# Scores of each head's last sixteen queries on the other diagonal of 32x32 squares, issued alternately with the small product with V

## The diff under test

The helper `few_row(j)` gives the partitions of head `j` in the shared tile of the last queries: 96, 64, 32, 0 for the heads 0 to 3, where it was 0, 32, 64, 96. The scores of the last queries thus use the squares (row band j, column band 3 - j), where they used (j, j), as the small product with V does before and after. The bias rows, the small transposes and the copy of the transposed tile follow the new places. The small product with V and the scores of the last queries are issued alternately, head by head, where all four of the first came before all four of the second.

```diff
+        def few_row(j):
+            return 32 * (HG - 1 - j)
...
-                g.dma_start(negbias[32 * j:32 * j + L - 128, :, HG, :],
+                g.dma_start(negbias[few_row(j):few_row(j) + L - 128, :, HG, :],
                             bscr[128:L, j:j + HG + 1:HG, :]).then_inc(S["bias_in"], 16)
...
                         v.tensor_copy(pt[t % 2][:, 0:HG, 128:L], psTL.rearrange("p (h q) -> p h q", h=HG)
-                                      [:, :, 0:L - 128]).then_inc(S["pt_d"], 1)
+                                      [:, ::-1, 0:L - 128]).then_inc(S["pt_d"], 1)
...
+                    def few_score(t, j):
+                        p, v, hg = t // 4, t // 2 % 2, t % 2
+                        return mmul(psS[HG][few_row(j):few_row(j) + 32],
+                                    q_sb[p % 2][32 * j:32 * j + 32, hg, L * v + 128:L * v + 160],
+                                    k_sb[p % 2][32 * j:32 * j + 32, hg, L * v:L * v + L])
+
                     def few_scores(t):
-                        p, v, hg = t // 4, t // 2 % 2, t % 2
                         for j in range(HG):
-                            last = mmul(psS[HG][32 * j:32 * j + 32],
-                                        q_sb[p % 2][32 * j:32 * j + 32, hg, L * v + 128:L * v + 160],
-                                        k_sb[p % 2][32 * j:32 * j + 32, hg, L * v:L * v + L])
+                            last = few_score(t, j)
                         return last
...
                     def few_transposes(t):
                         for j in range(HG):
-                            last = mmul(psTR[32 * j:32 * j + 32, 128:L], rest[t % 4][32 * j:32 * j + 32, HG],
-                                        eye[32 * j:32 * j + 32, 32 * j:32 * j + L - 128])
+                            at = few_row(j)
+                            last = mmul(psTR[32 * j:32 * j + 32, 128:L], rest[t % 4][at:at + 32, HG],
+                                        eye[at:at + 32, at:at + L - 128])
                         last.then_inc(S["prest"], 1)
...
-                    def attend_few(t):
+                    def attend_few(t, j):
                         at = t % NT
                         p, v, hg = at // 4, at // 2 % 2, at % 2
-                        for j in range(HG):
-                            few = slice(32 * j, 32 * j + 32)
-                            last = mmul(psO[32 * j:32 * j + 32], v_sb[p % 2][few, C + HD * hg:C + HD * hg + HD],
-                                        pt[t % 2][few, HG, :], start=False, stop=True)
-                        last.then_inc(S["av"], 1)
+                        few = slice(32 * j, 32 * j + 32)
+                        done = mmul(psO[32 * j:32 * j + 32], v_sb[p % 2][few, C + HD * hg:C + HD * hg + HD],
+                                    pt[t % 2][few, HG, :], start=False, stop=True)
+                        if j == HG - 1:
+                            done.then_inc(S["av"], 1)
...
                         few_transposes(t)
-                        if not (head and t == 0):
-                            attend_few(t - 1)
-                        if not (last and t + 4 >= NT):
-                            few_scores(t + 4)
+                        attended = not (head and t == 0)
+                        scored = not (last and t + 4 >= NT)
+                        for j in range(HG):
+                            if attended:
+                                attend_few(t - 1, j)
+                            if scored:
+                                few_score(t + 4, j)
```

More of the change, by code:

```diff
@@ L1345, in strip @@
                         attend(NT - 1)
-                        attend_few(NT - 1)
+                        for j in range(HG):
+                            attend_few(NT - 1, j)
                         pe.wait_ge(S["z_done"], n * NU)
```

## The computation

```python
# x: (8, 256, 96, 96); 8 heads of 32 channels; windows of 12x12, so L = 144 tokens
qkv = (win @ qkv_w.T + qkv_b).reshape(-1, L, 3, HEADS, HD).transpose(2, 0, 3, 1, 4)
q, k, v = (qkv[0], qkv[1], qkv[2])
attn = jnp.einsum('bhld,bhmd->bhlm', q, k) * SCALE
bias = rpb_table[REL_IDX].reshape(L, L, HEADS).transpose(2, 0, 1)
attn = jax.nn.softmax(attn + bias[None], axis=-1)
out = jnp.einsum('bhlm,bhmd->bhld', attn, v).transpose(0, 2, 1, 3).reshape(-1, L, C)
out = out @ proj_w.T + proj_b
```

## Baseline

| | |
|---|---|
| time, median of 3 runs | 8108.19 us (8096.44 to 8109.67) |
| time of the profiled execution | 8108.67 us |
| its span | 8107.0 us, 244968 instructions |
| TensorE matmul busy | 7526.3 us (93%) |
| TensorE weight load busy | 5508.5 us (68%) |
| VectorE busy | 5176.4 us (64%) |
| ScalarE busy | 5363.0 us (66%) |
| GpSimd busy | 2786.5 us (34%) |
| chain that ended last | PE 91%; DMA 4%; DVE 2%; issue 2%; ACT 1% |
| mean granted TensorE clock | 0.967 of full speed |

### Profiler output for the unedited kernel

How to read it: one execution, slowest core, us unless ns; L and a number is a source line. 1 busy time by engine, 2 the same in 40 slices (tenths; PEclk the granted TensorE clock), 3 DMA queues, 4 the chain that set the end, 5 groups by cost and what they waited for, 6 DMA issues and landing times.

```text
span 8107.0 us, 244968 instructions
## 1 busy us (share of the span) xinstructions
PE 7526.3 (93%) x82482; PEld 5508.5 (68%) x82482; DVE 5176.4 (64%) x19138; ACT 5363.0 (66%) x17484; POOL 2786.5 (34%) x3673
## 2 busy tenths in 40 slices
PE   9999999999999999999999999999999999999910
PEld 8998666766676666766676667666776667666710
DVE  4555678468755886478746785687648864787410
ACT  5554787558864886488747785587648864887544
POOL 1111444224432443144323443244324431444200
PEclk9999999999999999999999999999999999999965
DMA  7553000120003000300021101201031003000199
GB/s 125 96 106 77 26 23 23 43 81 31 23 18 99 30 31 20 97 23 30 30 64 47 31 23 34 90 23 32 18 98 32 23 28 94 26 30 16 61 370 408
DMA packets 406185, 523.64 MB, mean 65 GB/s; under 512 B 252704, under 2 KB 355520, under 8 KB 388672
## 3 DMA queue, kind: packets, MB, share of 16 engines
q1 hardware_dynamic: 388864, 431.63, 18.3%
q0 software_dynamic: 16192, 77.49, 2.4%
HBM read 357.10 MB, written 151.95 MB: 63 GB/s over the span
## 4 chain that ended last, share of the span: by engine, by line
PE 91%; DMA 4%; DVE 2%; issue 2%; ACT 1%; SPq 0%; DVEq 0%; POOL 0%; POOLq 0%; ACTq 0%
PE ps L1072 80%; PE ps L1221 5%; DMA AH<-y_scratch 2%; PE ps L1276 2%; PE ps L1218 2%; DMA out<-AH 1%; PE ps L1219 1%; DVE work L868 0%; DVE work L979 0%; DVE xs L914 0%; ACT AH L760 0%; DVE work L776 0%; ACT work L620 0%; DVE work L883 0%; ACT AH L547 0%
## 5 line engine op out<-in xcount | busy, mean ns | idle before, releaser
L620 ACT ACTIVATE work<-work 128x144 f32<-128x144 f32 x5120 | 2042.7, 403 | 19.0 <-DVE work L868 9.9
L1072 PE MATMUL ps<-work 32*32 32x144 f32 (+3 forms) x32902 | 1640.6, 299 | 63.8 <-issue 38.0
L868 DVE CUSTOM_DVE_ANT_0 work<-ps,negbias 128x144 f32<-128x144 f32 x5120 | 1249.4, 303 | 469.0 <-issue 380.5
L914 DVE SCALAR_TENSOR_TENSOR work<-xs,lw,work 128x570 f32<-128x570 f32 (+1 forms) x1920 | 1524.1, 824 | 0.0
L483 POOL TENSOR_TENSOR work<-work 128x80 f32<-128x80 f32 x1024 | 571.7, 558 | 2574.1 <-DVE work L875 2567.2
L1072 PEld LDWEIGHTS ps<-work 32*32 32x32 f32 (+2 forms) x32902 | 901.2, 126 | 606.8 <-issue 539.4
L486 POOL TENSOR_TENSOR work<-work 128x640 f32<-128x640 f32 x1024 | 1295.7, 1265 | 0.0
L1072 PE MATMUL ps<-work,wqkv 128*128 128x288 f32 x4096 | 1271.8, 433 | 7.9 <-DVE work L868 6.4
L620 ACT ACTIVATION_READ_ACCUMULATOR work<-work 128x1 f32 x5120 | 972.8, 190 | 0.0
L1072 PEld LDWEIGHTS ps<-work,wqkv 128*128 128x128 f32 x4096 | 698.1, 190 | 284.2 <-ACT work L608 48.6
L1072 PE MATMUL ps<-dct,AH 96*96 96x97 f32 (+1 forms) x7168 | 779.4, 261 | 9.7 <-ACT AH L547 9.2
(11 more groups left out here) (139 smaller groups left out, 11288.9 us busy)
## 6 DMA issues: line engine op xcount, KB each, us to landing
work<-in_x SPq DMA_DIRECT2D x128, 576.0 KB, 5.2
xs<-in_x SPq DMA_DIRECT2D x64, 1152.0 KB, 5.7
AH<-in_x SPq DMA_DIRECT2D x192, 384.0 KB, 3.4
y_scratch<-AH SPq DMA_DIRECT2D x192, 384.0 KB, 2.6
AH<-y_scratch SPq DMA_DIRECT2D x64, 1152.0 KB, 23.8
out<-AH POOLq DMA_DIRECT2D x64, 1152.0 KB, 17.2
work<-mask_scratch SPq DMA_DIRECT2D x128, 288.0 KB, 3.4
xs<-in_x SPq DMA_DIRECT2D x112, 96.0 KB, 5.7
```

The costliest lines, as they stand in the source:

```text
L620: o = act.activation(sp[t % 4][:, c, :], sp[t % 4][:, c, :], ACT.Exp, scale=-1.0, bias=mn[t % 4][:, c:c + 1], accum_out=den[t % 4][:, c:c ...
L868: v.tensor_tensor_reduce(out=sp[t % 4][:, c, :], in0=psS[c], in1=negbias[:, t % 2, c, :], scale=1.0, scalar=BIG, op0=ALU.add, op1=ALU.min, ...
L914: v.scalar_tensor_tensor(dst[:, ct, :, w0:w1], xs[side][:, ct, y0 + dy:y0 + dy + HS, w0 + dx - 1:w1 + dx - 1], lw[:, ct, tap:tap + 1], dst ...
L1072: return nc.tensor.matmul(o, l, r, start=start, stop=stop)
```

## A guess before measuring

TensorE was taken to bound the attention steps; 1024 steps at 0.24 us less give at most 246 us, of which about 85%, 210 us, was kept, for 7900 us, range 7840 to 8010 us.

## On the chip

Change in run time: -2.2%.

| | before | after |
|---|---|---|
| time, median | 8108.46 us (8096.44 to 8109.67, 4 runs) | 7930.31 us (7923.89 to 7932.44, 4 runs) |
| span of the profiled execution | 8107.0 us | 7927.8 us |
| TensorE matmul busy | 7526.3 us | 7289.6 us |
| span less TensorE busy | 580.7 us | 638.2 us |
| mean granted clock | 0.967 | 0.966 |

The change makes the kernel faster: ratio 0.9782, 95% interval 0.9765 to 0.9799, or 178 us. TensorE computes for 237 us less, and 58 us of that come back as time in which it waits.

A forecast was written before the change was run, and what follows sets the result against it.

The forecast's parts named there:

- TensorE sets the time in the attention: Attention steps: TensorE is busy 59.66 of 60 us, while VectorE and ScalarE have about a fifth free.
- Squares of one band can take different data at once, so two rounds replace four; at most 246 us: Small product with V and last queries' scores: eight squares at once, 0.24 us less per step over 1024 steps.
- Nothing is added: Whole change: the same number of instructions, and copies of the same size.
- About 85% of it, 210 us, stays: Attention steps: VectorE and ScalarE have less slack and some waits open, so 210 us of at most 246 is kept.
- The way to the other side: squares of one band do not run together: Small products, heads back to back: bands start in turn, three more 0.12 us rounds per step, about 8480 us; slower 0.08.

## Afterwards

### Why the prediction was right

The main cause: products on the same 32 x 32 square of TensorE start in turn, 0.12 us apart, and products on distinct squares run side by side, in the same band of rows too. The small product with V and the scores of the last queries, sixteen instructions, shared four squares and needed four rounds of 0.12 us per attention step. On eight squares they need two: a step's stretch from the large product with V to the next scores takes 0.82 us where it took 1.06 us, and TensorE's busy time falls by 237 us (7526.3 to 7289.6).

The steps of the prediction, one by one:

- *TensorE sets the time in the attention.* Right: 237 us less computing there made the kernel 178 us faster, and 234 us put back into a variant with twelve distinct squares, by eight more instructions per step on used squares, made that one 176 us slower.
- *Squares of one band can take different data at once, so two rounds replace four; at most 246 us.* Right, within 4% (237 us of busy time). With the new squares in the old issue order the kernel took 7927.17 us, the same as the whole change; with the alternate order on the old squares it took 8132.6 us. The Trainium skill states this in general in the page TensorEngine Tiling (Array Packing), section Key Properties: "Different tiles can execute LdWeights and Matmul in parallel". The trace agrees, up to 24 instructions under way at once on twelve squares.
- *Nothing is added.* Right: the number of instructions is the same, and VectorE's copy that now reads the four heads in reverse takes 221 ns on average as before.
- *About 85% of it, 210 us, stays.* The term that was mis-sized: 178 us stayed, three quarters of the 237. The 85% was an allowance for waits that it did not name. TensorE now comes to the next QKV piece before ScalarE has copied the last one out of the bank, behind the exponentials and the copy of the attention output, and its idle time before the QKV pieces rises from 7.9 to 47.6 us. Before the large product with V it rises by 14 us more, and what ends that wait is not shown. With ScalarE's two copies exchanged, so that the QKV piece comes first, the idle time before the QKV pieces is 7.9 us again, and the changed kernel took 7874.44 us, 56 us less; the same exchange in the kernel before, where that wait does not stand, made it slightly slower (8118.78 us). So most of the loss was a new wait that came from ScalarE's order.
- *The way to the other side: squares of one band do not run together.* It did not occur. It priced three more rounds of 0.12 us per step, some 370 us more. What it supposed of back-to-back issue shows in small, where the two products of a head share a square and are issued one right behind the other: 24 us more than the kernel before.

What the alternate order brings where the squares differ is nothing that could be measured. It costs 24 to 26 us where some squares are still shared: with two of the four heads moved, the kernel took 8134.53 us alternately and 8106.07 us in the old order.

### What to carry to other kernels

Count the instructions of each square, not those of the array: small products that share a square wait for each other. Here, moving all of one group to free squares took two of four rounds away, while moving half of the group gained nothing. Which square a product uses is chosen by the partitions of its operands and its output, so it can often be changed by permuting where a tile's parts lie, at the cost of an access pattern in a copy, which here took the same 221 ns as before. After TensorE has become faster, look again at the order of the copies that free its banks, since an order that cost nothing before the change cost 56 us after it. And compare waits by the place where the engine stands idle: the name that a profile gives to what ended them can change while the wait stays.

### What the runs showed of the hardware that was not expected

- Squares start out of the program's order: with the small transposes ahead of the products in the program, a product starts at 3008.10 us on its own square while transposes still start at 3008.12 to 3008.14 us.
- Eight further instructions per step on four free squares cost 0.024 us per step in time (7945.43 against 7920.91 us) and 0.04 us in TensorE's busy time (7312.7 against 7275.1 us); on used squares 0.17 us in time and 0.23 us in busy time.
- Where two products share a square, issuing them alternately is 24 us slower over the program than one group after the other (8132.6 against 8108.7 us).
